# One key tile of two chunks in a step, and reciprocals spread by DMA instead of by matmul

### What is the reference?

```python
scores = einsum('bhnd,bhjcd->bhnjc', q, kc) / sqrt(Dh)     # q: 2048 nodes, kc: 8 chunks of 256 keys
scores = clip(scores, -10.0, 10.0)
scores = where(mask == 0, -10.0, scores)
attn = softmax(scores, axis=-1)                            # over the 256 keys of one chunk
ctx = einsum('bhnjc,bhjcd->bhnd', attn, vc)                # the chunks are summed
out = layernorm(ctx @ Wo.T + bo + x) * gamma + beta
```

### What was edited?

- A step now takes one key tile of each of two chunks; two steps make a pair of chunks (a group G; 32 groups). Keys of the two chunks go to different partitions of ps_n, which has two banks now, one for each half (b) of the value columns. The pair of numerators is complete after two steps. The GpSimd sum of two key tiles now joins two steps.
- The denominators of a pair are summed by 32 columns of ones in one `total`, a step after the pair, in the bank ps_d; each pair is copied out, gathered in one DMA, inverted on VectorE, written to DRAM and read back by four broadcasting DMAs into rec. For groups 0 to 26 ScalarE then copies rec into ps_d (`put_rec`), from where `scale` reads it; later groups read rec itself. The selection matrix, its matmuls, the high and low parts and ps_r are gone.
- The two masks of an adjacency tile are made one step apart on VectorE (after the first round), and GpSimd waits for both.
- `add` sums pairs in two tiles (chunks); once a round two DMAs swap the halves of one of them and a `fold` adds them. Rows of Wo are loaded in a matching order.
- Behind the last step, the last two groups are inverted in place from ps_d without a DMA, the last one in two halves of the columns, and the projection is summed from the parts.

```diff
-EXS = LEAD + 1
-PAIRED = NIT0 * NC - 1
+EXS = 3
 H_BY_VECTOR = (2, 3)
-PSS = 3
-HC = NC // 2
-HALVES = 2 * NIT0
-LAG = 7
-NS = LAG + 2
-RE = P // (2 * HC)
-SEL_ROWS = 32
+PSS = 4
+PAIRS = NC // 2
+NG0 = NIT0 * PAIRS
+NS = 8
+RE = P // 4
+ADDS = 2 * PAIRS - 1
+LATE = NG0 - 4
+PUT = NG0 - 6
+AT_ONCE = 8
...
-MASKS = ((2, 0, 1, 1, 1, 1, 1, 1), (1, 0, 1, 0, 1, 1, 0, 1),
-         (1, 1, 0, 1, 1, 0, 1, 1), (1, 0, 0, 0, 0, 0, 1, 0), (0, 1, 0, 1, 0, 1, 0, 1), (0, 1, 0, 0, 1, 1, 0, 0))
+MASKS = ((2, 0, 1, 1, 1, 1, 1, 1), (0, 1, 0, 1, 0, 1, 0, 1), (1, 1, 0, 1, 0, 1, 0, 1),
+         (0, 1, 0, 0, 1, 0, 0, 0), (0, 1, 0, 1, 0, 1, 0, 1), (0, 1, 0, 0, 1, 0, 1, 0), (0, 1, 0, 1, 0, 0, 0, 0))
...
+    def key_tile(c, k):
+        return c // 2 * 2 * TPC + k * TPC + c % 2
+    def slot_tiles(ap, c):
+        return ap[:, key_tile(c, 0):key_tile(c, 1) + 1:TPC, :]
+    def weighed(g):
+        return g // 2 * 3 + (3 if g % 2 else 1)
...
+    def edges_of(step):
+        return masks.get(divmod(step, NC), ())
+    def kept_of(step):
+        return edges_of(step) if step < AT_ONCE else edges_of(step - 1) if step > AT_ONCE else ()
+    def kept_through(step):
+        return FIRST_MASKS + sum(len(kept_of(k)) for k in range(step + 1))
+    def edged_through(step):
+        return FIRST_MASKS + sum(len(edges_of(k)) for k in range(step + 1))
+    def totals(step):
+        G = (step - 1) // 2 if step % 2 else (step - 2) // 2
+        return [G] if 0 <= G < NG0 and (G > LATE) == (step % 2 == 1) else []
+    def saved_dens(step):
+        return [G for G in totals(step - 1) if G < NG0 - 2]
+    def inverted_dens(step):
+        return saved_dens(step - 1)
+    def scales(step):
+        G, b = divmod(step - 5, 2)
+        return [(G, b)] if G >= 0 and step < NIT0 * NC - 1 else [(NG0 - 3, 0), (NG0 - 3, 1)] if step == NIT0 * NC - 1 else []
...
-            def gather(hf):
-                sp.wait_ge(den_saved, hf + 1)
-                if hf:
-                    sp.wait_ge(rec_lo, hf)
+            def gather(G):
+                sp.wait_ge(den_saved, G + 1)
+                if G >= 2:
+                    sp.wait_ge(rec_out, 16 * (G - 1))
+                sp.dma_start(den_t[:, G % 2, :], den[0:P:32, :].rearrange("q (i e) -> q i e", i=RE)).then_inc(den_moved, 16)
+            def spread(G):
+                sp.wait_ge(inverted, G + 1)
+                if G >= 2:
+                    sp.wait_ge(rec_in, 64 * (G - 1))
+                sp.dma_start(d["rec"][G % 2].rearrange("q (i e) -> (q i) e", i=RE), den_t[:, G % 2, :]).then_inc(rec_out, 16)
+                sp.wait_ge(rec_out, 16 * (G + 1))
+                if 2 <= G <= PUT + 2:
+                    sp.wait_ge(rec_put, G - 1)
+                elif G > PUT + 2:
+                    sp.wait_ge(scaled, 2 * (G - 1))
                 for q in range(4):
-                    sp.dma_start(den_t[q * 32:(q + 1) * 32, :], den[q * 32:q * 32 + HC // 2, :].rearrange(
-                        "m (i e) -> m i e", i=RE)).then_inc(den_moved, 16)
-            def scatter(hf):
-                if hf == 0:
-                    sp.wait_ge(rows_clear, 3)
-                sp.wait_ge(rec_lo, hf + 1)
-                if hf >= 2:
-                    sp.wait_ge(spread, (hf - 1) * HC)
+                    sp.dma_start(rec[q * 32:(q + 1) * 32, G % 2, :], d["rec"][G % 2, q, :].partition_broadcast(32)).then_inc(rec_in, 16)
+            def swap(it):
+                sp.wait_ge(added, it * ADDS + ADDS - 1)
+                if it >= 2:
+                    sp.wait_ge(y_proj, it // 2 * 2)
                 for k in range(2):
-                    sp.dma_start(rec[k * 2 * NC:k * 2 * NC + 2 * HC, hf % 2, :].bitcast(F32).rearrange("r (i e) -> r i e", i=RE),
-                                 rec_t[:, k, :].bitcast(F32)).then_inc(rec_moved, 16)
+                    sp.dma_start(ctx[half(k), it % 2, :], chunks[half(1 - k), 1, :]).then_inc(swapped, 16)
...
             def weigh(it, c):
-                for t in range(TPC):
-                    pe.wait_ge(probs, (it * NC + c) * 2 + t + 1)
-                    for e in range(0, P, QUARTER):
-                        mm = pe.matmul(ps_n[e:e + QUARTER, :], vt[:, it % 2, c * TPC + t, e:e + QUARTER],
-                                       ex[:, (it * NC + c) % EXS, t, e // DH, :], start=(t == 0), stop=(t == TPC - 1),
-                                       tile_position=(0, e))
-                mm.then_inc(num_done, 1)
-            def total(it, c):
-                for cc in (c - 1, c):
+                g = it * NC + c
+                for k in range(2):
+                    pe.wait_ge(probs, 2 * g + k + 1)
+                for b in range(2):
+                    if c % 2 == 0 and g:
+                        pe.wait_ge(num_saved, g - 1 + b)
+                    for k in range(2):
+                        for h in range(2):
+                            q, e = (k * 2 + h) * 32, h * DH + (b ^ k) * 32
+                            mm = pe.matmul(ps_n[q:q + 32, b, :], vt[:, it % 2, key_tile(c, k), e:e + 32],
+                                           ex[:, g % EXS, k, h, :], start=(c % 2 == 0), stop=(c % 2 == 1),
+                                           tile_position=(0, q))
+                    if c % 2 or b:
+                        mm.then_inc(num_done, 1)
+            def total(G):
+                for k in range(2):
                     for h in range(2):
-                        q, g = tile_of(it * NC + cc, h), it * NC + cc
-                        parts = [pair_sum[:, g % PSS, h, :]] if g < PAIRED else [ex[:, g % EXS, t, h, :] for t in range(TPC)]
-                        for k, part in enumerate(parts):
-                            mm = pe.matmul(ps_d[q * 32:(q + 1) * 32, :], onehot[:, c % HC // 2, :], part, start=(c % HC == 1),
-                                           stop=(c % HC == HC - 1 and k == len(parts) - 1), tile_position=(0, 32 * q))
+                        q = (k * 2 + h) * 32
+                        mm = pe.matmul(ps_d[q:q + 32, :], held.ones[:, 0:32], pair_sum[:, (2 * G + k) % PSS, h, :],
+                                       start=True, stop=True, tile_position=(0, q))
                 mm.then_inc(den_done, 1)
-            def broadcast(g, dst):
-                pe.matmul(dst, sel[:, g % 2 * 2 + g % HC // 2, :], rec[:, g // HC % 2, :], start=True, stop=True).then_inc(spread, 1)
...
                         score(nit, nc_, 0)
-                    old = g0 + c - LAG
-                    if old >= 0:
-                        pe.wait_ge(rec_moved, (old // HC + 1) * 32)
-                        pe.wait_ge(scaled, old)
-                        broadcast(old, ps_r[:, :])
                     if ahead:
                         pe.wait_ge(clipped, g0 * 2 + 2 * (c + 1) + 2)
                         score(nit, nc_, 1)
-                    if g0 + c:
-                        pe.wait_ge(num_saved, g0 + c)
-                    if not ahead and c == NC - 1:
-                        pe.wait_ge(clipped, NIT0 * 2 * NC)
-                        for k in range(1, HC):
-                            broadcast(old + k, bank[k - 1])
                     weigh(it, c)
-                    if c % 2:
-                        pe.wait_ge(summed, min(g0 + c + 1, PAIRED))
-                        if c % HC == 1 and g0 + c > 1:
-                            pe.wait_ge(den_saved, (g0 + c) // HC)
-                        total(it, c)
+                    for G in totals(g0 + c):
+                        pe.wait_ge(summed, 2 * G + 2)
+                        if G:
+                            pe.wait_ge(den_saved, min(G, NG0 - 2))
+                        if G >= 2:
+                            pe.wait_ge(scaled, 2 * min(G - 1, PUT + 1))
+                        if G == NG0 - 1:
+                            pe.wait_ge(inverted, NG0 - 1)
+                        total(G)
...
-            def invert(hf):
-                dve.wait_ge(den_moved, hf * 64 + 64)
-                dve.reciprocal(den_t[:, :], den_t[:, :]).then_inc(inverted, 1)
-            def high_rec(hf):
-                dve.wait_ge(inverted, hf + 1)
-                if hf:
-                    dve.wait_ge(rec_moved, hf * 32)
-                dve.tensor_copy(rec_t[:, 0, :], den_t[:, :]).then_inc(rec_hi, 1)
-            def low_rec(hf):
-                dve.wait_ge(rec_hi, hf + 1)
-                dve.tensor_tensor(rec_t[:, 1, :], den_t[:, :], rec_t[:, 0, :].bitcast(F32),
-                                  ALU.subtract).then_inc(rec_lo, 1)
-            def scale(it, c, src):
-                dve.wait_ge(spread, it * NC + c + 1)
-                dve.wait_ge(num_saved, it * NC + c + 1)
-                dve.tensor_tensor(num_slot(it, c), src, num_slot(it, c), ALU.mult).then_inc(scaled, 1)
+            def invert(G):
+                dve.wait_ge(den_moved, 16 * (G + 1))
+                dve.reciprocal(den_t[:, G % 2, :], den_t[:, G % 2, :]).then_inc(inverted, 1)
+            def scale(G, b, by):
+                dve.wait_ge(num_saved, 2 * G + b + 1)
```

(215 more changed lines are left out.)

159 lines of the change are left out of this document (73 added, 86 removed).

### What does the profiler show before the change?

How to read it: one execution, slowest core, us unless ns; L and a number is a source line. 1 busy time by engine, 2 the same in 40 slices (tenths; PEclk the granted TensorE clock), 3 DMA queues, 4 the chain that set the end, 5 groups by cost and what they waited for, 6 DMA issues and landing times. The chain is left out here.

```text
span 604.0 us, 10336 instructions; the slowest of 8 cores (601.7 to 604.0 us)
## 1 busy us (share of the span) xinstructions
PE 568.0 (94%) x3854; PEld 213.7 (35%) x3854; DVE 500.9 (83%) x659; ACT 322.2 (53%) x563; POOL 282.2 (47%) x188
## 2 busy tenths in 40 slices
PE   3999999999999999999999999897999999999975
PEld 2663223223233333333233333473333333323311
DVE  4557788998997897778985577876999999999994
ACT  1555787677775768766776747247971201201201
POOL 1303647777778888678987588620000200200201
PEclk9999999999999999999999999998999999999998
DMA  7631433223230114210030000620810020020011
GB/s 213 156 98 29 128 117 83 71 74 108 74 105 4 27 51 106 70 42 3 4 105 8 2 20 10 135 72 2 168 43 1 1 71 1 2 69 2 2 35 36
DMA packets 34682, 35.46 MB, mean 59 GB/s; under 512 B 8888, under 2 KB 25144, under 8 KB 34632
## 3 DMA queue, kind: packets, MB, share of 16 engines
q1 hardware_dynamic: 34632, 34.79, 21.5%
HBM read 29.82 MB, written 4.23 MB: 56 GB/s over the span
## 5 line engine op out<-in xcount | busy, mean ns | idle before, releaser
L694 DVE SCALAR_TENSOR_TENSOR ex<-ps_s,mask_log 128x1024 f32<-128x1024 f32 x128 | 155.0, 1217 | 44.9 <-PE ps_s L443 44.4
L1096 POOL TENSOR_TENSOR pair_sum<-ex 128x1024 f32<-128x1024 f32 x63 | 149.7, 2377 | 87.4 <-ACT ex L924 53.0
L924 ACT ACTIVATE ex<-ex 128x1024 f32<-128x1024 f32 x128 | 135.3, 1057 | 74.3 <-DVE ex L694 74.0
L443 PE MATMUL ps_s<-qT,kT 64*128 64x512 f32 x512 | 141.1, 620 | 4.0 <-DVE ex L694 3.6
L1312 PE MATMUL ps_n<-pr,hT 128*32 128x512 f32 x1024 | 123.6, 599 | 0.2
L452 PE MATMUL ps_n<-ex,vt 128*32 128x512 f32 x1024 | 123.1, 598 | 0.0
L1391 DVE SCALAR_TENSOR_TENSOR pr<-rho,tau,m 128x1024 f32<-128x1024 f32 x96 | 120.8, 1325 | 0.0
L1574 POOL TENSOR_TENSOR fill<-whall,einv 128x512 f32<-128x512 f32 x8 | 14.0, 1764 | 168.4 <-DVE einv L1415 168.4
L443 PEld LDWEIGHTS ps_s<-qT,kT 64*128 64x128 f32 x512 | 51.2, 185 | 67.7 <-issue 38.6
L1325 PE MATMUL ps_d<-pr,vrep 128*32 128x512 f32 x480 | 62.3, 593 | 4.5 <-DVE pr L1391 4.5
L1109 POOL TENSOR_TENSOR ctx<-ctx,num 128x512 f32<-128x512 f32 x44 | 58.0, 1319 | 13.4 <-DVE num L716 13.0
(11 more groups left out here) (170 smaller groups left out, 554.9 us busy)
## 6 DMA issues: line engine op xcount, KB each, us to landing
adjt<-in_adjT SPq DMA_DIRECT2D x32, 512.0 KB, 3.9
ex<-in_x SPq DMA_DIRECT2D x4, 512.0 KB, 9.4
kT<-s_er SPq DMA_DIRECT2D x1, 2048.0 KB, 14.0
rho<-s_er SPq DMA_DIRECT2D x2, 1024.0 KB, 12.7
xo<-s_x SPq DMA_DIRECT2D x4, 512.0 KB, 10.6
out<-eb SPq DMA_DIRECT2D x8, 256.0 KB, 2.3
xin<-in_x SPq DMA_DIRECT2D x3, 512.0 KB, 6.1
s_x<-y SPq DMA_DIRECT2D x3, 512.0 KB, 3.6
```

What stands on the lines that cost most here:

```text
L443: mm = pe.matmul(ps_s[:, t, h, :], kT[half(h), it % 2, jt * P:(jt + 1) * P], qT[half(h), it % 2, :], start=True, stop=True)
L694: dve.scalar_tensor_tensor(out=ex[:, g % EXS, t, :, :], in0=ps_s[:, t, :, :], scalar=-LIM, in1=mask_log[:, it // KC % 2, c * TPC + t, :].u ...
L924: nc.scalar.activation(e, e, ACT.Exp).then_inc(probs, 1)
L1096: nc.gpsimd.tensor_tensor(pair_sum[:, g % PSS], ex[:, g % EXS, 0], ex[:, g % EXS, 1], ALU.add).then_inc(summed, 1)
```

### What were the times without the change?

| | before |
|---|---|
| median of 3 runs | 606.98 us (606.9 to 608.8) |
| the profiled execution's own time | 606.28 us |
| its span on the slowest core | 604.0 us |
| PE busy | 568.0 us (94%) |
| VectorE busy | 500.9 us (83%) |
| ScalarE busy | 322.2 us (53%) |
| GpSimd busy | 282.2 us (47%) |

### What happened to the run time?

Run time went up by 2.5%.

The changed kernel took 623.27 us (median of 4 runs), against 607.12 us before. The ratio is 1.0247, with a 95% interval from 1.0194 to 1.030: slower by about 15 us, where 588 us was forecast. One of its four runs (661.7 us, with one die at a granted clock near 0.90) is a disturbed one and isn't in the ratio.

What follows compares the result with a forecast made beforehand. The prediction took TensorE to bound layer 0; 23 us of broadcasts less 7 us of waits leaves 16 us, and some 3 us go behind the loop: 607 - 16 - 3 = 588 us, range 580 to 599 us.

Steps and rivals of the forecast that it cites:

- One costs 0.41 us of TensorE: In the loop, each broadcast matmul takes 0.41 us of TensorE's full queue; 57 of them make 23 us.
- TensorE bounds the loop: In layer 0 TensorE is the bound, busy 82.53 of 85 us and 88.22 of 90 us, at full clock.
- 7 us of such waits: In the loop, scores waiting for VectorE's mask or residual steps keep back 7 of the 23 us, leaving 16 us.
- The three DMA trips of each reciprocal: ScalarE and TensorE's next total wait for them; 1 us in some 30 groups gives 618 us; chance of slower 0.10.
- The shared bank: In the loop, the prediction said only that TensorE's next total waits in order for the reciprocal.
- The clock: In layer 0 the prediction read TensorE as at full clock and gave the clock no term.
- "Some 3 us more" behind the loop: Behind the loop, halving the single 3.36 us reciprocal and dropping the spreading matmuls between scale steps saves some 3 us.
- The masks in two steps smooth VectorE: In the loop, making the two masks in different steps smooths the waits of scores for VectorE; no separate size given.
- Small readings: VectorE loses high and low parts, about 0.49 us each, 16 times, and gains 14 small reciprocals, ending a little lighter.
- the two stretches: The first two profiled stretches, 85 and 90 us, where TensorE would fall to about 75.5 and 80.5 us.

### Why was the prediction wrong?

The prediction was 588 us: 16 us off the loop from 57 broadcast matmuls that leave TensorE's queue, and 3 us off the part behind it. The kernel took 623.27 us, 15 us more than before by the ratio of 1.0247.

The main cause: what was removed was worth only 4 to 5 us, and what came with the new order costs about 20. The kernel before, with 56 of the 57 broadcasts left out and nothing else, took a ratio of 0.9916 (5.1 us less), and 0.9927 (4.4 us less) when TensorE's wait for their DMA was left out too. On the other side, the part behind the loop grew from 231.0 to 237.2 us on the median core; there the last projection ends 5.0 us later, with 48 matmuls in place of 16. The loop's last clip moved from 371.9 to 376.9 us on the median core and to 384.7 us on the slowest, whose lag behind the others makes up the rest.

- **"One costs 0.41 us of TensorE."** Wrong, the step that failed first. 0.41 us is the time from the broadcast's start to the next matmul's. A score block is 2.14 us with a broadcast in it and 1.91 us without: 0.23 us, since the broadcast uses 64 rows, and its weight load starts together with one of the scores'. The price of all 57 was at most 13 us, not 23, and it could be read from the first steps of the trace before, which have none.
- **TensorE bounds the loop.** Right as read, but by a small margin. With the broadcasts gone from the old order, TensorE's wait for clips rose from 3.0 to 9.2 us, and 4.4 us of 13 came through.
- **"7 us of such waits" in the new order.** Wrong in size. VectorE's clips wait 63.5 us in the loop on the slowest core, against 43.9 us before. Of this, 13.1 us (0 before) is for GpSimd's sums, which join two steps now and hold three ex slots. TensorE stands 13.1 us before the totals and 7.3 us before the values.
- **The three DMA trips of each reciprocal.** Named as the way to the other side, with 1 us of delay in each of some 30 groups, hence 618 us. They are real, but one cause among several, and that 618 us lies near the result is luck. On the slowest core 8 of ScalarE's copies waited for landings, 13.3 us in all. With constants in their place the ratio fell from 1.0247 to 1.0168, about 5 us, and the mean of the eight cores by 2.3 us.
- **The shared bank.** Not seen beyond a clause: a total can't start until the scale two groups back has read the bank of the denominators, and that scale stands behind clips and residual work. Moving the total half a step later gave about 5 us (ratio 1.0165) by bringing the slowest core closer to the rest; the mean core gained 0.4 us. With both cures the ratio is 1.0146, so the two gains overlap. The clips' wait for GpSimd is 27.5 us then, and their waits in all are no shorter (65.1 us). No run prices that last wait by itself, so its share is open.
- **The clock.** Not in the sum. After 6 us in which TensorE was busy for 2.13, it was granted 0.50 for the next 6, and four matmuls took 3.78 instead of 1.98 us. The slowest core's mean fell from 0.994 to 0.985. By the clock it wasn't granted in the loop, this is an estimated 5 us at most of the 13.2 us by which its last clip starts later than the fastest core's. With the total moved, two cores at 0.999 and 0.988 both took 615.9 us, so the clock doesn't settle which core is late. What spreads the cores is open beyond this.
- **"Some 3 us more" behind the loop.** Wrong in sign: it became 6.2 us longer. I saw one reciprocal cut in halves, and put the projection at nothing, although it is now summed from parts that are each multiplied: 48 matmuls instead of 16. Its main run starts as early as before on all cores but the slowest (16.7 us after the last clip, 17.2 before), and it ends 27.0 instead of 22.0 us after it. The second layer's first values stand behind it now and no longer ahead of it. VectorE does 6.86 us of wide reciprocals there instead of 3.36, and six scales with both operands in SBUF took 10.18 us, but since the projection starts no later on seven cores, they don't account for the loss there. This part is read from the traces; no run tested it alone.
- **The masks in two steps smooth VectorE.** Right: back in one step, the ratio was 1.0312, and the mean of the eight cores rose from 614.3 to 621.7 us. It was never enough.
- **Small readings.** The low part of the reciprocals took 0.36 us in the mean over all 15 times, and the high part 0.52 us, where the prediction has 0.49 us and 16 times; the small reciprocals went from 15 to 30, 15 more and not 14. With 16 and 17 broadcasts at 0.41 us the two stretches would fall to about 76 and 81 us of TensorE, not 75.5 and 80.5. Neither changes the forecast.

### What carries over to other kernels?

Price a matmul that leaves a packed queue by comparing blocks with and without it, not by the distance to its successor; one that uses half of the rows may run beside its neighbour. When the bound engine leads by about 10% only, as here, the next one can give back most of a gain, so ask first what a kernel with that work simply left out would take. A result that crosses DRAM and then stands in the fixed orders of ScalarE, VectorE and TensorE needs slack in each of them. The code behind the loop has to be added up operation by operation, on every engine: an addition that is saved by multiplying each part comes back as matmuls. And where the slowest core is the metric, look at the mean of the cores beside it: a cure can pull in the slowest core without making the others faster.

### What did the runs show of the hardware?

- A multiply on VectorE with both inputs in SBUF took 0.63 to 0.69 us when GpSimd did nothing beside it, and up to 2.89 us otherwise (1.43 in the mean), against 0.66 us with one input in PSUM. Masks made beside GpSimd's sums took 1.33 instead of about 0.82 us.
- A matmul on 64 rows between matmuls on 64 rows lengthened their block by 0.23 us, though its own row shows 0.79 us and the next one started 0.41 us later.
- A 128x512 reciprocal takes 3.35 us on VectorE, a 128x256 one 1.75 us, a 128x16 one 0.24 us.
- After 6 us in which TensorE was busy for 2.13 us, its granted clock was 0.50 for the next 6 us.
- DMAs of 64 KB from DRAM landed in 2.1 us in the median and in 6.7 us at most. With the DMA waits away, equal cores still ended 12 us apart, whereas before they kept within 2.3 us.
